# Two attention layers and a mixture of experts on one core: the rows' norms cut into tiles and moved, and their transposes sent through another PSUM bank

**Profile.** How to read it: one execution, slowest core, us unless ns; L and a number is a source line. 1 busy time by engine, 2 the same in 40 slices (tenths; PEclk the granted TensorE clock), 3 DMA queues, 4 the chain that set the end, 5 groups by cost and what they waited for, 6 DMA issues and landing times.

```text
span 2188.6 us, 38283 instructions
## 1 busy us (share of the span) xinstructions
PE 1861.2 (85%) x12142; PEld 1481.1 (68%) x12142; DVE 1570.2 (72%) x3685; ACT 1308.8 (60%) x3728; POOL 1212.5 (55%) x1299
## 2 busy tenths in 40 slices
PE   4889888998888998999899899999950999999980
PEld 3666666666665766776667676777650999999980
DVE  6867877786776687778777877777742577777755
ACT  2545555554555576777677767777731566667650
POOL 5523533332453587678767876766306565566645
PEclk9999999999999999999999999999975999999995
DMA  5000110000110000000001010000005455555523
GB/s 212 25 25 25 38 36 25 25 25 25 39 35 25 25 25 25 25 25 25 25 25 42 23 35 25 25 25 11 11 1 192 165 195 194 195 200 201 201 81 112
DMA packets 83269, 147.38 MB, mean 67 GB/s; under 512 B 4656, under 2 KB 60464, under 8 KB 82736
## 3 DMA queue, kind: packets, MB, share of 16 engines
q1 hardware_dynamic: 80048, 137.14, 18.3%
q0 software_dynamic: 3072, 8.39, 1.2%
HBM read 127.16 MB, written 18.35 MB: 66 GB/s over the span
## 4 chain that ended last, share of the span: by engine, by line
PE 65%; DVE 14%; ACT 8%; issue 7%; POOL 6%; DMA 0%; ACTq 0%; POOLq 0%; DVEq 0%
PE bank L763 6%; PE bank L768 6%; PE bank L753 6%; PE bank L739 5%; PE bank L743 4%; PE bank L856 4%; PE bank L858 4%; PE bank L857 4%; PE bank L781 3%; PE bank L704 3%; PE bank L782 3%; PE bank L783 3%; DVE probs L1144 3%; PE bank L705 3%; PE bank L706 3%
## 5 line engine op out<-in xcount | busy, mean ns | idle before, releaser
L958 ACT ACTIVATE probs<-bank,negmax 128x128 f32<-128x128 f32 (+3 forms) x768 | 412.0, 536 | 275.8 <-DVE negmax L1132 274.1
L1132 DVE TENSOR_REDUCE negmax<-bank 128x1 f32<-128x128 f32 (+3 forms) x768 | 364.8, 475 | 200.3 <-PE bank L745 199.8
L969 ACT ACTIVATE probsT<-bank 128x128 f32<-128x128 f32 (+3 forms) x768 | 343.1, 447 | 248.9 <-PE bank L753 242.5
L1144 DVE TENSOR_SCALAR probs<-probs,rinv 128x128 f32<-128x128 f32 (+3 forms) x768 | 468.5, 610 | 0.1
L753 PE MATMUL bank<-identity,probs 128*128 128x128 f32 x1920 | 344.2, 278 | 35.2 <-ACT probsT L969 20.8
L575 POOL TENSOR_TENSOR times_cos<-projected,cosT 128x512 f32<-128x512 f32 x80 | 109.4, 1368 | 357.3 <-ACT projected L935 357.0
L753 PEld LDWEIGHTS bank<-identity,probs 128*128 128x128 f32 x1920 | 208.3, 142 | 91.5 <-DVE probs L1144 44.0
L608 POOL TENSOR_TENSOR q_hl<-projected,ones 64x512 fp32r<-64x512 f32 x128 | 137.9, 1077 | 146.0 <-issue 137.2
L856 PE MATMUL bank<-slot_hi,w_hi 128*128 128x256 f32 x736 | 210.6, 286 | 2.0 <-DVE slot_lo L1297 2.0
L858 PE MATMUL bank<-slot_hi,w_lo 128*128 128x256 f32 x736 | 208.9, 284 | 0.0
L857 PE MATMUL bank<-slot_lo,w_hi 128*128 128x256 f32 x736 | 208.8, 284 | 0.0
(11 more groups left out here) (182 smaller groups left out, 5102.1 us busy)
## 6 DMA issues: line engine op xcount, KB each, us to landing
w_even<-w_in_dram SPq DMA_DIRECT2D x36, 1024.0 KB, 7.0
w_odd<-w_in_dram SPq DMA_DIRECT2D x33, 1024.0 KB, 7.0
w_qkv<-wa_in_dram SPq DMA_DIRECT2D x16, 768.0 KB, 4.4
w_qkv<-wb_in_dram SPq DMA_DIRECT2D x16, 768.0 KB, 4.3
w_o<-oa_in_dram SPq DMA_DIRECT2D x16, 512.0 KB, 3.7
w_o<-ob_in_dram SPq DMA_DIRECT2D x16, 512.0 KB, 3.8
slot_tok<-slot_rows SPq DMA_DIRECT2D x23, 256.0 KB, 9.5
slot_results<-result SPq DMA_DIRECT2D x23, 256.0 KB, 2.2
```

Source lines behind the costliest of these rows:

```text
L958: act.activation(probs[:, i, 0:w], score_bank[unit % N_SCORE][:, 0:w], ACT.Exp, bias=negmax[:, i:i + 1], accum_out=rowsum[:, i:i + 1]).the ...
L969: act.activation(probsT[:, j % 2, i, 0:q + 1, q * P:(q + 1) * P], turn_bank[unit % N_TURN][:, 0:(q + 1) * P].rearrange("p (k n) -> p k n", ...
L1132: dve.tensor_reduce(negmax[:, i:i + 1], score_bank[unit % N_SCORE][:, 0:(Q_ORDER[unit % QT] + 1) * P], AX_X, ALU.max, negate=True).then_in ...
L1144: dve.tensor_scalar(probs[:, i, 0:w], probs[:, i, 0:w], rinv[:, i:i + 1], None, ALU.mult)\
```

**Starting point.**

| | us |
|---|---|
| median of 3 runs | 2193.84 (2192.15 to 2196.68) |
| the profiled execution | 2190.33 |
| its span in the profile | 2188.6 |

**Computes.**

```python
x = x + _layernorm(attn_A(_layernorm(x)))      # 16 heads of 128, 4 key/value heads, biases, rotary turn
x = x + _layernorm(ffn(_layernorm(x)))
# ffn:  h = x + attn_B(rmsnorm(x, ln1_w))      # 32 heads of 64, 8 key/value heads
#       return h + moe(rmsnorm(h, ln2_w))      # 8 experts, 2 per row
# both attentions are causal; attn_A begins with rmsnorm(x, ln_weight)
```

**Change tried.** The tables of the norms are written anew. `norm_stats`, `norm_rows`, `add_stats`, `add_norm` and `keep_rows` become one event per tile, at four units instead of one, each tile with its own semaphore count (`stats_ready` is new; the gather waits for it). POOL's root chains move: for batches 1 to 3 ahead of A from unit 9 to unit 10, for batch 0 ahead of B from unit 4 to 9 and from unit 2 to 10, for the others ahead of B from units 7 and 6 to unit 13. The transposes of rows go to `o_bank` and to units 9 and 13 in A, 11 and 19 in B (before: `x_bank`, 4 and 8, and 5 and 19); DVE's share of them comes at the same unit and not one later. `turn_v` comes one unit earlier, at 5 in A and at 4 in B (step 16 keeps 5).

```diff
-     3: [("split_o", 1, -1), ("values", 2, -1)], 4: [("split_o", 2, -1), ("project", T_K, 1)],
-     6: [("turn_v", 0, 0), ("split_o", 3, -1), ("project", 0, 1)], 7: [("values", 3, -1)], 8: [("project", 1, 1)],
+     3: [("split_o", 1, -1), ("values", 2, -1)], 4: [("split_o", 2, -1), ("project", T_K, 1)], 5: [("turn_v", 0, 0)],
+     6: [("split_o", 3, -1), ("project", 0, 1)], 7: [("values", 3, -1)], 8: [("project", 1, 1)],
...
-     5: [("turn_v", 0, 0), ("split_o", 1, -1)], 6: [("split_o", 2, -1)], 7: [("split_o", 3, -1), ("values", 3, -1)],
+     4: [("turn_v", 0, 0)], 5: [("split_o", 1, -1)], 6: [("split_o", 2, -1)],
+     7: [("split_o", 3, -1), ("values", 3, -1)],
...
-JOIN = {3: [("split_o", 0, -1), ("values", 2, -1)]}
+JOIN = {3: [("split_o", 0, -1), ("values", 2, -1)], 4: [], 5: [("split_o", 1, -1), ("turn_v", 0, 0)]}
+def spread(kind, step, units):
+    return tuple((kind, step, u, i) for i, u in enumerate(units))
-NORM_INPUT = (("norm_stats", 0, 8), ("norm_gather", 0, 9), ("norm_scale", 0, 9), ("norm_rows", 1, 8),
-              ("rows", 2, 4, 0), ("rows", 2, 8, 1))
-NORM_MIDDLE = (("add_stats", 0, 3), ("add_gather", 0, 4), ("add_scale", 0, 4), ("add_norm", 0, 6), ("add_rows", 0, 8),
-               ("norm_stats", 1, 1), ("norm_gather", 1, 2), ("norm_scale", 1, 2), ("norm_rows", 1, 6),
-               ("rows", 2, 4, 0), ("rows", 2, 8, 1), ("keep_rows", 2, 11))
-NORM_MIDDLE_B = (("add_stats", 0, 6), ("add_gather", 0, 7), ("add_scale", 0, 7), ("add_norm", 0, 10),
-                 ("add_rows", 0, 16), ("norm_stats", 1, 5), ("norm_gather", 1, 6), ("norm_scale", 1, 6),
-                 ("norm_rows", 1, 12), ("rows", 2, 5, 0), ("rows", 2, 19, 1), ("keep_rows", 2, 23))
+NORM_INPUT = (*spread("norm_stats", 0, (6, 7, 8, 9)), ("norm_gather", 0, 10), ("norm_scale", 0, 10),
+              *spread("norm_rows", 1, (6, 7, 8, 9)), ("rows", 2, 9, 0), ("rows", 2, 13, 1))
+NORM_MIDDLE = (*spread("add_stats", 0, (5, 6, 7, 8)), ("add_gather", 0, 9), ("add_scale", 0, 9),
+               *spread("add_norm", 0, (12, 13, 14, 15)), ("add_rows", 1, 1),
+               *spread("norm_stats", 1, (6, 7, 8, 9)), ("norm_gather", 1, 10), ("norm_scale", 1, 10),
+               *spread("norm_rows", 2, (1, 2, 3, 4)), ("rows", 2, 9, 0), ("rows", 2, 13, 1),
+               *spread("keep_rows", 3, (5, 6, 7, 8)))
+NORM_MIDDLE_B = (*spread("add_stats", 0, (8, 10, 11, 12)), ("add_gather", 0, 13), ("add_scale", 0, 13),
+                 *spread("add_norm", 0, (18, 20, 22, 24)), ("add_rows", 0, 28),
+                 *spread("norm_stats", 1, (8, 10, 11, 12)), ("norm_gather", 1, 13), ("norm_scale", 1, 13),
+                 *spread("norm_rows", 1, (19, 20, 22, 24)), ("rows", 2, 11, 0), ("rows", 2, 19, 1),
+                 *spread("keep_rows", 2, (24, 25, 27, 28)))
...
-X_NUMBER = in_order(("project", "output", "rows"), [("rows", 0, (0, False)), ("rows", 1, (0, False))]
-                    + [("project", t, 0) for t in FIRST_TILES])
-O_NUMBER = in_order(("values", "turn_v"), [])
+X_NUMBER = in_order(("project", "output"), [("project", t, 0) for t in FIRST_TILES])
+O_NUMBER = in_order(("values", "turn_v", "rows"), FIRST_ROWS)
...
             def turn_rows(k, key):
-                number = X_NUMBER["rows", k, key]
-                pe.wait_ge(rows_ready, NORM_NUMBER[key] + 1)
+                number = O_NUMBER["rows", k, key]
+                pe.wait_ge(rows_ready, QT * (NORM_NUMBER[key] + 1))
                 if number:
-                    pe.wait_ge(x_bank_empty, number)
+                    pe.wait_ge(o_bank_empty, number)
...
                 for kind, which, of in EVENTS.get(n - 1, []):
                     if kind == "project" and which != T_V and layer(of) == 0:
                         rotate(of, which)
-                    elif kind == "rows":
-                        take_rows(which, of)
                 for kind, which, of in EVENTS.get(n, []):
...
-                        stats_of(x, batch(of[0]))
+                        tile_stats(x, of[0] * QT + which)
+                    elif kind == "rows":
+                        take_rows(which, of)
                     elif kind == "norm_gather":
+                        dve.wait_ge(stats_ready, measured[0])
                         gather(batch(of[0])).then_inc(norm_gathered, 1)
```

More of the change, by code:

```diff
@@ L156, in in_order @@
     return {e: i for i, e in enumerate(order)}
-X_NUMBER = in_order(("project", "output", "rows"), [("rows", 0, (0, False)), ("rows", 1, (0, False))]
-                    + [("project", t, 0) for t in FIRST_TILES])
-O_NUMBER = in_order(("values", "turn_v"), [])
-ROWS_NUMBER = in_order(("rows",), [("rows", 0, (0, False)), ("rows", 1, (0, False))])
+FIRST_ROWS = [("rows", k, (0, False)) for k in range(KT)]
+X_NUMBER = in_order(("project", "output"), [("project", t, 0) for t in FIRST_TILES])
+O_NUMBER = in_order(("values", "turn_v", "rows"), FIRST_ROWS)
+ROWS_NUMBER = in_order(("rows",), FIRST_ROWS)
 NORM_ORDER = [(0, False)] + sorted({e[2] for ev in EVENTS.values() for e in ev if e[0] == "norm_stats"},
@@ L699, in project @@
             def project(step, t):
-                pe.wait_ge(x_bank_empty, X_NUMBER["project", t, step])
+                number = X_NUMBER["project", t, step]
+                if number:
+                    pe.wait_ge(x_bank_empty, number)
+                if t == T_K and step % G == 0:
+                    pe.wait_ge(o_bank_empty, O_NUMBER["rows", KT - 1, (step % FIRST // G, layer(step) == 1)] + 1)
                 pe.wait_ge(w_ready, project_number(step, t) + 1)
@@ L949, in take_rows @@
                 act.wait_ge(rows_turned, ROWS_NUMBER["rows", k, key] + 1)
-                act.activation(hT_hi[:, hT_slot(b), k, :], x_bank[:, :], ACT.Copy,
+                act.activation(hT_hi[:, hT_slot(b), k, :], o_bank[:, :], ACT.Copy,
                                scale=ln_w[:, int(middle), k:k + 1]).then_inc(hT_high_ready, 1)
@@ L971, in take_turned, with scaled @@
                                ACT.Copy).then_inc(pt_ready, 1)
[L973 to L977, removed]
+            def scaled(dst, factor, shifts, src, i, done):
+                act.activation(dst[:, i, :], src[:, i, :], ACT.Identity, scale=factor[:, i:i + 1],
+                               bias=shifts[:, i:i + 1]).then_inc(done, 1)
             for t in TILE_ORDER:
@@ L1073, in _ @@
         def _(dve):
-            count = [0, 0]
+            count, measured = [0, 0], [0]
             def link(ins):
@@ L1093, in batch, with norm_rows @@
                 return range(b * QT, (b + 1) * QT)
-            def norm_rows(key):
-                b = key[0]
+            def norm_rows(key, tile):
+                i = key[0] * QT + tile
                 dve.wait_ge(norm_scaled, NORM_NUMBER[key] + 1)
@@ L1099, in norm_rows @@
                     dve.wait_ge(rows_turned, KT * NORM_NUMBER[key])
[L1100 to L1103 removed]
+                dve.tensor_scalar(htok[:, tile, :], x[:, i, :], scale[:, i:i + 1], shift[:, i:i + 1],
+                                  ALU.mult, ALU.add).then_inc(rows_ready, 1)
             def take_rows(k, key):
@@ L1107, in take_rows @@
                 dve.wait_ge(hT_high_ready, ROWS_NUMBER["rows", k, key] + 1)
-                dve.scalar_tensor_tensor(out=hT_lo[:, hT_slot(b), k, :], in0=x_bank[:, :],
+                dve.scalar_tensor_tensor(out=hT_lo[:, hT_slot(b), k, :], in0=o_bank[:, :],
                                          scalar=ln_w[:, int(middle), k:k + 1],
                                          in1=hT_hi[:, hT_slot(b), k, :].bitcast(F32),
-                                         op0=ALU.mult, op1=ALU.subtract).then_inc(x_bank_empty, 1)
+                                         op0=ALU.mult, op1=ALU.subtract).then_inc(o_bank_empty, 1)
             def rotate(step, t):
@@ L1164, in _ @@
             gather(batch(0)).then_inc(norm_gathered, 1)
-            norm_rows((0, False))
+            for i in range(QT):
+                norm_rows((0, False), i)
             dve.wait_ge(tables_loaded, 5 * 16)
```

23 lines of the change are left out of this document (12 added, 11 removed).

**Estimate beforehand.** PE, busy 85% of the span, was taken as the bound, lengthened by order and waiting. A's 56.5 and B's 12.5 us, less 3, made 66 off 2190.33: 2124, forecast 2127 with the median's 3.5; range 2104 to 2158.

**Effect.** New time over old: 0.9757, so faster.

The changed kernel takes 2140.17 us (median of 4 runs, 2134.85 to 2146.14), the kernel before 2192.99 beside it: a ratio of 0.9757, 95% interval 0.9726 to 0.9788. That is inside the range of the prediction, and 13 us above its forecast of 2127. The profiled execution took 2137.58 us, its span 2135.8.

The account below looks back on a forecast made before the run.

Parts of the forecast that it names:

- The likeliest case: Whole kernel: shorter waits in A and B bring 2127 us, bounds 2112 to 2142; chance 0.60.
- A: steps 0, 1, 3 to 5, 7 to 9, 11: Attention A: earlier turn_v and spread tiles gain 17.0 us in six low-clock steps, 2.5 in steps 0, 7, 8.
- A: rows steps 2, 6, 10, 14: Attention A: rows through o_bank bring four steps from 52.5 to 44.9 us in the mean, gaining 30.4.
- A: step 13: Last part of A: POOL's chain moved behind the cosine product, 51.02 to 42.4 us, addition's 0.5 included; gain 8.6.
- B: Attention B: moved chains gain 13.0 us in steps 17, 21, 25, less 0.5 for tiles of steps 20 and 24: 12.5.
- reserve for low stretches: Whole sum: 3 us taken off for a low clock stretch or two that stay.
- The failed step: Attention B, steps 17, 21, 25: chain at unit 13 brings each to 51.2 us, a gain of 13.0.
- one of the prediction's own signs of being wrong: Attention B: the prediction is wrong if steps with tiles grow.
- The clock as a rival: Attention A: many shorter gaps leave low stretches in 12 steps, giving back 20 to 34 us: 2147 to 2161; chance 0.22.
- The slower case: Units 5 in A and 4 in B: longer handovers lose 73 us, 2200; decides from about 3.4 us at unit 5; chance 0.05.
- the one without gain: Whole kernel: waits move elsewhere, every norm step keeps its length, time within 0.2%, some 4 us; chance 0.03.
- More gained: Attention A: POOL meets DVE less, plain steps fall towards 38.31 us busy time, 2105 to 2112; chance 0.10.

Follow-up runs that it names:

- The last two kernels above: Changed kernel with B's row tiles a step later and step 13's row addition at unit 3: 2117.03 us; that plus A's turned rows one unit later: 2118.76 us.

**Why the prediction came out as it did.**

**The likeliest case held in A; in B a step failed.** One more term was mis-sized, and in A some credit was put to the wrong part. Predicted off the profiled execution: 66 us; measured 52.8.

| term | predicted | measured |
|---|---|---|
| A: steps 0, 1, 3 to 5, 7 to 9, 11 | 19.5 | 19.3 |
| A: rows steps 2, 6, 10, 14 | 30.4 | 29.8 |
| A: step 13 | 8.6 | 6.1 |
| A: steps 12 and 15 | -2.0 | -1.3 |
| B | 12.5 | 2.6 |
| reserve for low stretches | -3 | within the rows above |
| ahead of step 0 | 0 | 0.4 |
| from the last step on | 0 | -4.2 |

**The failed step** is "Three steps (17, 25 like the first row, 21) become 51.2: a gain of 2 x 3.7 + 5.6 = 13.0". They came to 56.2 and lost 1.8 in all; 17 and 25 grew by 1.3 and 1.2, which was one of the prediction's own signs of being wrong. The wait for the output weights went as foretold, and DVE's wait for the chain was 1.56 us, inside the 1 to 2 named. What the step left out was the price of the four row tiles where they were put. Their length is not new: the earlier trace rows held it (0.41 to 1.44), and at unit 12 of the kernel before four of them took 4.88 us too, without a wait of PE behind them. At units 19 to 24 they take 5.1 us in a stretch where DVE has 2.3 us to spare (14.76 less 12.50), with the wait for the chain ahead of them. The A part of the prediction asked what lies on DVE's path, the B part did not. The runs show it from both sides: with the tiles elsewhere and the chain left at 13, the steps are at 50.8, so the chain's move itself was priced well, and the 51.2 would have been a little too high; with the chain early and the tiles left, step 17 is at 53.64. B's 2.6 come mostly from steps that the sum had at nothing: 18, 22 and 26 gained 3.2 together (to 51.44 each, where 52.5 was expected), step 18 in part because a low stretch went.

**Step 13** was mis-sized by the addition: 0.5 for its meeting with DVE, where PE's wait for the values' projection is 2.47 us, with a low stretch behind it, against 0.85 with the addition two units later; there the step takes 41.4. "DVE's slack ahead of the values projection hides most of it" was wrong there. The Trainium skill, SBUF — State Buffer, section "SBUF: two separate sides", has one of the two hold the port for its whole instruction; the trace agrees (DVE's 2.72 us beside POOL's 2.67), and the prediction quoted it but took less.

**A's other terms** came out close (41.02 for 41.2, 41.45 for 41.9, 41.85 for 42.3, 44.46 for 44.8), though the credit was put wrongly. Under "turn_v" the prediction booked the clock's return in steps 1, 4, 5 and 9; the turn alone left these at 44.4 to 45.0, and bursts in the changed kernel brought them to 44.4 to 45.3. There the low stretch came behind a wait of 2.72 to 2.81 us ahead of the output, in all ten such steps of these two kernels; with the old turn it came behind the 2.15 for the copy in most steps. Either could bring it, so both had to go. Of the rows steps the bank and the new units alone gave 4.2 us each (52.5 to 48.3 in the mean), and with everything but the turn they are at 48.4; the rest came with the turn. Two things in these sums are luck. Step 0 lost 1.4 us (39.00 to 40.40) where 0.5 was to be gained, and other steps made up for it. And only one of the four rows steps, 10, got a low stretch: with B's tiles a step later, where A's program is the same, all four did, and A took 684.17 us instead of 680.54.

**The clock as a rival** fell: 13 of 16 steps of A stand at 1.00. But its condition did not come about either, as the waits became fewer and not only shorter (56 instead of 70). The Trainium skill, TensorE: Matmul & The Clock Gate, section "A second HAM failure mode: psum-queue depth-cycling", would have had the clock swing with frequent short gaps; A, which has fewer than before, does not try that, and in B step 19, with five waits of 1.2 us at most, stays at 50.31 and 1.00. The length of one wait does not tell when the clock falls. It fell behind 2.47 us in step 13, behind the 1.95 at the rows in step 10 but not behind the 1.96 in steps 2 and 6, and behind 1.6 in steps 17, 21 and 25 of B; it did not fall in steps 7 and 8 of the kernel before, which have the wait of 2.15 for the copy. What else decides is not shown. A rows step with a low stretch is 1.6 us longer than one without (46.11 and 44.46).

**The slower case and the one without gain** did not occur: unit 5's wait came to 1.25 us, far from 3.4. **More gained** did not either, 41.02 against a busy time of 38.05. **From the last step on**, 4.2 us were lost though only the values' turn of that step changed there: PE is busy for 74.78 us instead of 70.57 in the first 110 us, with as many matmuls, at a granted clock of 0.80 instead of 0.83. The last two kernels above have the changed kernel's program from there on, and take 641.6 and 647.1 us for it (their last steps begin at 1472.3 and 1472.9, their spans are 2113.9 and 2120.0), so it need not be the change's doing. Why the clock falls one way or the other there was not tried.

**What to carry to other kernels.**

The same work can cost nothing in one place and microseconds in another: before moving a DVE instruction to a place beside GpSimd, take the longest duration of that line in the trace, and ask how much of the stretch DVE has to spare there. Where a clock level hangs on waits, all waits of a step count: removing one of two may give nothing (step 4 stayed at 44.4), so parts tried singly can look worthless that are needed together. When a chain is moved out of the way, move its consumers behind the work that it displaces.

**What the hardware showed that was not expected.**

- Statistics on DVE are not held up by POOL where row tiles are: 44 statistics of the changed kernel last 0.41 to 0.42 us each, and half of them lie beside work of POOL, as two in step 21 (995.12, 997.08) beside the splits of the keys, while its row tiles in B take 1.1 to 1.4 us beside the splits, and a scaling of probabilities 2.58 us beside the addition at the start of step 21:

```profile
974.16 2.39 POOL L653 TENSOR_TENSOR x<-x,acc 128x1024 f32<-128x1024 f32 x1
...
974.24 2.58 DVE L1160 TENSOR_SCALAR probs<-probs,rinv 128x512 f32<-128x512 f32 x1
```

- That meeting costs PE little: the step with it and without the tiles is 50.78 long, one without any norm 50.31.
- From the last step on, the nine changed kernels with the same order of work there took 641.5 to 648.7 us in their profiles.
